# A wide self-attention stage: DMAs of sixteen rows, LayerNorm three batches ahead, output projection two behind

## The chip, the core and the metric

The kernel runs on one core of a Trainium2 chip. The metric is the device time of one execution in microseconds. TensorE (PE) multiplies matrices into eight PSUM banks, VectorE (DVE), ScalarE (ACT) and GpSimd (POOL) compute elementwise, and SyncE (SP) issues the DMAs. Each engine takes its instructions in program order, and semaphores written into the kernel hold them back.

## The reference

Four transformer layers act one after another on `x` of 16 batches x 256 tokens x 128 channels. The stage at hand is the first half of layer 1's attention block, a self-attention with 16 heads of width 32, cut here to what it computes:

```python
x = _ln(xx, ln1_g, ln1_b)                       # kept in XA
xn = _ln(x, lnx_g, lnx_b); yn = _ln(x, lny_g, lny_b)
q = einsum('bsc,hcd->bhsd', xn, wq); k, v = (same from yn)
a = softmax(einsum('bhsd,bhtd->bhst', q, k) * D ** (-0.5), axis=-1)
a = a * mask                                    # keys later than the query stay
o = einsum('bhst,bhtd->bhsd', a, v)
x_out = x + o @ li1_w + li1_b
```

The mask comes after the softmax, so the denominators are sums over all keys and the numerators sums over the masked ones.

## The kernel before

The whole program is one launch; each stage is a function that loops over the 16 batches and ends at a barrier. The change lies in `wide_self_attention` alone, called once as stage `own1` (it also deletes functions that nothing calls, `bank_uses`, `lend_attention` and `cross_attention`). The stage keeps all data in SBUF.

A batch `n` is done in four slots, one for each group of four heads. In slot `gr`:

- PE writes the scores of four heads into four banks (L1222 adds the maxima's shift, L1227 multiplies k by q). ACT takes their exponentials (L1125) into `prob`. POOL copies the diagonal blocks under the mask (L1059), then adds the two halves of the keys (L1065, "sums" below). PE multiplies by V (numerators) and by ones (denominators), both at L1233, one slot later. Each head's denominator thereby comes out 32 times, on its 32 partitions. ACT copies numerators and denominators to `Oraw` (L1132, `raw_heads`).
- For the next batch, PE computes the scores once more in bf16 for their maxima (L1204), two rounds in each slot, rounds 0 to 7, each into the banks FA and FB; DVE reduces both (L977). After round 7 DVE spreads the maxima (L984), PE transposes them (L1213, `shift`), ACT copies them (L1120); the next batch's scores wait for that.
- Slot 1 also holds the next batch's values (PE L1193 and L1195, DVE L970, ACT L1115), slot 2 the transposition of the normalised tokens of `n+2` (PE L1174, ACT L1104 and L1105), slot 3 their q, the end of the batch their k (PE L1187, DVE L966, ACT L1111).

The banks FA and FB are shared by rounds, values, transposition, q, k, shift and the output projection `out` (FB). The order of their uses is written out in the lists `fa` and `fb` (`bank_order`); each use waits until the engine that empties the bank has done the use before it.

The LayerNorm of batch `n+2` is spread over DVE's slots in five steps (`ln(0)` to `ln(4)`: statistics, L204, L211, statistics, apply L197). POOL computes the reciprocal standard deviations for it (`ln_pool`, L157 to L162), the first in slot 0, the second in slot 1.

The normalisation by the denominators of batch `n-1` goes over SP: four DMAs gather one row of each head out of `Oraw` into `sums` (L950, issued as ACT fills them), DVE takes the reciprocals (L990) in slot 1, four DMAs of 128 KB spread them over the partitions into `shared` (L941), POOL multiplies (L1071) at the end of slot 2, ahead of slot 3's masks, PE projects (L1259) at the batch's end, behind the shift, and DVE adds the residual (L995, `final`), which POOL has summed with the bias (L1085).

`per_batch` writes the first `apart` batches and the last three out and puts those between into a loop of two batches a turn.

## Time and profile before

| | us |
|---|---|
| median of 3 runs | 2741.2 |
| lowest and highest | 2740.14, 2746.59 |
| the profiled execution | 2736.59 |
| its span, first to last instruction | 2734.8 |
| PE busy in the span | 1983.2 (73%) |
| DVE, POOL, ACT busy | 1678.0, 1015.8, 941.8 |
| mean granted clock of PE | 0.86 |

The profiled execution is one run of its own; its span leaves out what lies before the first and after the last instruction. The stage lies between about 904 and 1434.7 us of the span. Busy times count an instruction from start to end; idle time in brackets is that of the engine before the instruction, with what ended it.

### The profile page before, as it was taken

The page shows a single profiled execution, that of the slowest core. Times are in us where ns is not written, and L with a number is a line of the kernel's source. Part 1 is how long each engine was busy: PE and PEld are TensorE (multiplying, and loading weights), DVE is VectorE, ACT ScalarE, POOL GpSimd, SP SyncE. Part 2 cuts the span into 40 slices and gives each one's busy share as a digit, 9 for nine tenths or more (in the row PEclk, how much of TensorE's full clock was granted, in tenths as well). Part 3 has the DMA queues.
Part 4 walks back from the last instruction along what each step waited for, and adds up shares of the span by engine and source line. Part 5 has one row for each costly group of instructions (what it writes and reads, how often), then busy time and mean ns, then how long its engine had stood idle before and what let it go on. Part 6 is the DMA issues. An engine that isn't in the chain of part 4 may idle for free. (4 is left out here: it accounts for less than half of the span.)

```text
span 2734.8 us, 52914 instructions
## 1 busy us (share of the span) xinstructions
PE 1983.2 (73%) x17181; PEld 1291.4 (47%) x17188; DVE 1678.0 (61%) x4320; ACT 941.8 (34%) x1961; POOL 1015.8 (37%) x1781
## 2 busy tenths in 40 slices
PE   3888867649997677777638798987777222599856
PEld 1555534336665344444327466676544111377632
DVE  3666657654444555655503599835676666588759
ACT  0433323222221444444414344541133243355421
POOL 3343321020000577777644344453210345344310
PEclk8999978859999899998869799999888555599959
DMA  4000000000000000011100000000000000000000
GB/s 123 2 0 0 1 1 1 1 0 1 0 0 27 9 17 16 16 18 19 18 16 0 11 1 0 1 0 31 1 1 0 0 0 0 1 1 0 1 4 27
DMA packets 21386, 25.15 MB, mean 9 GB/s; under 512 B 3168, under 2 KB 17184, under 8 KB 21152
## 3 DMA queue, kind: packets, MB, share of 16 engines
q1 hardware_dynamic: 21280, 23.79, 3.6%
q8 instruction: 60, 0.98, 0.1%
q14 instruction: 46, 0.38, 0.0%
HBM read 13.04 MB, written 2.10 MB: 6 GB/s over the span
## 5 line engine op out<-in xcount | busy, mean ns | idle before, releaser
L977 DVE TENSOR_REDUCE negmax<-bank 128x2 f32<-128x512 f32 x256 | 164.5, 685 | 101.7 <-PE bank L1204 101.4
L1913 POOL TENSOR_TENSOR E<-E,recips 128x512 f32<-128x512 f32 x128 | 133.8, 1045 | 236.9 <-DVE recips L1872 236.8
L1065 POOL TENSOR_TENSOR prob<-prob 128x256 f32<-128x256 f32 x256 | 192.4, 781 | 0.0
L1125 ACT ACTIVATE prob<-bank 128x512 f32<-128x512 f32 x256 | 132.1, 603 | 134.5 <-PE bank L1227 134.5
L378 POOL TENSOR_SCALAR_AFFINE_SELECT prob<-prob 128x256 f32<-128x256 f32 x256 | 99.8, 406 | 206.9 <-ACT prob L419 206.9
L306 DVE TENSOR_REDUCE negmax<-bank 128x2 f32<-128x512 f32 (+1 forms) x192 | 123.7, 687 | 75.5 <-PE bank L480 75.5
L2056 PE MATMUL bank<-KX,xT 128*128 128x512 f32 x256 | 145.1, 651 | 22.5 <-ACT KX L1967 18.5
L419 ACT ACTIVATE prob<-bank 128x384 f32<-128x384 f32 x256 | 106.3, 496 | 140.7 <-PE bank L506 140.7
L160 POOL TENSOR_SCALAR veps<-mv 128x2 f32<-128x2 f32 x160 | 35.3, 221 | 320.7 <-DVE mv L191 318.1
L162 POOL TENSOR_TENSOR rstd<-veps,minus_half 128x2 f32<-128x2 f32 x192 | 136.9, 713 | 16.0
L1977 ACT ACTIVATE E<-E 128x512 f32<-128x512 f32 x128 | 80.7, 630 | 156.9 <-DVE E L1864 156.7
L2470 DVE TENSOR_TENSOR gated<-silu,bank 128x256 f32<-128x256 f32 x144 | 60.5, 420 | 120.7 <-ACT silu L2495 120.7
L157 POOL TENSOR_SCALAR veps<-mv 128x2 f32<-128x2 f32 x32 | 6.4, 201 | 327.8 <-DVE mv L191 325.4
L2073 PE MATMUL bank<-VO,PT 128*128 128x128 f32 x1024 | 124.5, 275 | 0.0
L2758 PE MATMUL bank<-identh,ints_b 128*128 128x128 bf16 x128 | 16.5, 311 | 148.5 <-ACT ints_b L2724 148.5
L648 DVE TENSOR_REDUCE negmax<-bank 128x8 f32<-128x512 f32 x128 | 82.6, 688 | 65.2 <-PE bank L805 57.4
L2495 ACT ACTIVATE silu<-bank 128x256 f32<-128x256 f32 x144 | 55.1, 382 | 190.9 <-PE bank L2512 190.9
L2073 PEld LDWEIGHTS bank<-VO,PT 128*128 128x128 f32 x1024 | 119.2, 192 | 0.0
L1059 POOL TENSOR_SCALAR_AFFINE_SELECT prob<-prob 128x256 f32<-128x256 f32 x256 | 97.3, 405 | 46.6 <-ACT prob L1125 42.0
L1861 DVE TENSOR_REDUCE nm<-bank 128x8 f32<-128x512 f32 x128 | 87.3, 682 | 40.7 <-PE bank L2056 36.6
L2528 PE MATMUL bank<-weights_first,gated 128*128 128x128 f32 (+1 forms) x576 | 100.6, 297 | 0.0
L1981 ACT ACTIVATE PT<-bank 128x512 f32<-128x512 f32 x128 | 76.3, 596 | 69.8 <-PE bank L2063 68.8
(345 smaller groups left out, 5279.6 us busy)
## 6 DMA issues: line engine op xcount, KB each, us to landing
shared<-recips SPq DMA_DIRECT2D x64, 128.0 KB
out_x<-X SPq DMA_DIRECT2D x16, 128.0 KB, 1.8
row_tile<-in_rows SPq DMA_DIRECT2D x1, 1792.0 KB, 13.7
weights_first<-in_L_w SPq DMA_DIRECT2D x3, 512.0 KB, 5.8
sums<-Oraw SPq DMA_DIRECT2D x64, 4.0 KB
ctxT<-in_ctxT SPq DMA_DIRECT2D x2, 256.0 KB, 9.6
weights_first<-in_L_w SPq DMA_DIRECT2D x2, 256.0 KB, 5.1
weights_second<-in_L_w SPq DMA_DIRECT2D x2, 256.0 KB, 2.8
```

The costliest lines, as they stand in the source:

```text
L162: pool.tensor_tensor(out=buf.rstd[k][:, :], in0=buf.veps[k][:, :], in1=buf.minus_half[:, :], op=ALU.pow).then_inc(rstd, 1)
L306: dve.tensor_reduce(negmax[:, qt, :].rearrange("p (g j) -> p g j", g=G)[:, g0:g0 + nh, 2 * jp + odd], bank[:, 0:512].rearrange("p (h k) -> ...
L378: pool.affine_select(out=b[:, 0:3:2, :], in_=b[:, 0:3:2, :], compare_op=ALU.is_ge, fill=0.0, base=0, pattern=[[0, 2], [1, P]], channel_mul ...
L419: act.activation(prob[h % (2 * HG)][:, :], SC[h % HG][:, 0:SW], ACT.Exp, scale=cfg.scale).then_inc(s.exp_done, 1)
L977: dve.tensor_reduce(negmax[:, qt, :].rearrange("p (g j) -> p g j", g=G)[:, g0:g0 + 2, 2 * jp + odd], two_groups(bank), AX_X, ALU.max, nega ...
L1059: pool.affine_select(out=b[:, 4:6, :], in_=b[:, 0:4:3, :], compare_op=ALU.is_gt, fill=0.0, base=0, pattern=[[0, 2], [-1, P]], channel_mult ...
L1065: pool.tensor_tensor(out=exps[:, 0:T], in0=exps[:, 0:T], in1=exps[:, T:2 * T], op=ALU.add).then_inc(s.summed, 1)
L1125: act.activation(prob[h % (2 * HG)][:, 0:512], SC[h % HG][:, :], ACT.Exp, scale=cfg.scale).then_inc(s.exp_done, 1)
L1913: pool.tensor_tensor(out=by_head(E[u]), in0=by_head(E[u]), in1=recips[u][:, :].unsqueeze(2).to_broadcast([P, HU, TC]), op=ALU.mult).then_i ...
L2056: pe.matmul(S[u % 2][:, :], g.xT[p][:, qt * P:(qt + 1) * P], KX[p][:, c, :], start=True, stop=True).then_inc(s.s_full, 1)
L2073: last = pe.matmul(OB[:, qt * P:(qt + 1) * P], PT[2 * qt + c][:, k, :], VO[p][:, 4 * c + k, :], start=c == 0 and k == 0, stop=c == 1 and k ...
L2528: last = pe.matmul(Y[p][:, t * P:(t + 1) * P], prob[u % 3][0:r, t * P:(t + 1) * P], w2, start=(u == 0 and t == 0), stop=(u == U - 1), skip ...
```

## The change

The gathers take 16 rows of `Oraw` (each denominator four times) instead of 4, so `sums` and `recips` have 64 rows, and each DMA of `shared` reads 16 rows and writes each 8 times instead of 4 rows 32 times. DVE's LayerNorm works on `n+3` instead of `n+2`, with a third one in the prologue; POOL's second rstd moves to slot 2. DVE's reciprocals move behind the values, the apply step `ln(4)` between rounds 5 and 6. POOL multiplies at the end of the batch, behind slot 3's sums, and adds residual and bias of `n-1` in slot 1. PE projects batch `n-2` in slot 1, between rounds 1 and 2, and DVE's `final` of `n-2` stands between the same rounds. ACT waits for the normalised heads of `n-2` before it overwrites their numerators. The first three batches are written out.

```diff
@@ -897,7 +881,8 @@
 
 def wide_self_attention(nc, g, name, cfg):
 
-    D = cfg.D
+    D, COPIES = cfg.D, 4
+    ROWS_OF = HG * COPIES
     rounds = [(qt, jp, g0) for qt in range(2) for jp in range(2) for g0 in (0, 2)]
     NR = len(rounds)
     maxima_in = {slot: [2 * slot, 2 * slot + 1] for slot in range(G)}
@@ -906,8 +891,8 @@
                     ("q", 2), ("max7", 1), ("k", 2), ("shift", 1)],
                     first=[("x", 0), ("q", 0), ("k", 0), ("x", 1), ("q", 1), ("k", 1)] + [(e, 0) for e in top]
                     + [("shift", 0), ("v", 0)])
-    fb = bank_order([(e, 1) for e in top[0:3]] + [("v", 1)] + [(e, 1) for e in top[3:7]]
-                    + [("q", 2), ("max7", 1), ("k", 2), ("out", -1)],
+    fb = bank_order([(e, 1) for e in top[0:2]] + [("out", -2), ("max2", 1), ("v", 1)] + [(e, 1) for e in top[3:7]]
+                    + [("q", 2), ("max7", 1), ("k", 2)],
                     first=[("q", 0), ("k", 0), ("q", 1), ("k", 1)] + [(e, 0) for e in top] + [("v", 0)])
     with ExitStack() as ctx:
         s = sem_space(nc, ctx, name, LN_SEMS + " a_full a_free b_full b_free negmax_ready scores_ready exp_done "
@@ -920,7 +905,7 @@
         blocks = [x[:, :].rearrange("p (b q) -> p b q", q=P) for x in prob]
         Oraw = sb("Oraw", [P, 3 * G, T])
         oT, shared = two("oT", [P, G, T]), two("shared", [P, G, T])
-        sums, recips = sb("sums", [H, T]), sb("recips", [H, T])
+        sums, recips = sb("sums", [COPIES * H, T]), sb("recips", [COPIES * H, T])
         negmax, negmax4 = sb("negmax", [P, NT, H]), sb("negmax4", [P, NT, HG, SLOT], BF16)
         negmaxT = two("negmaxT", [P, T], BF16)
         row = [slice(SLOT * j, SLOT * (j + 1)) for j in range(HG)]
@@ -939,7 +924,8 @@
                 sp.wait_ge(s.recip_done, n + 1)
                 for gr in range(G):
                     sp.dma_start(shared[p][:, gr, :],
-                                 recips[HG * gr:HG * (gr + 1), :].unsqueeze(1).to_broadcast([HG, SLOT, T])
+                                 recips[ROWS_OF * gr:ROWS_OF * (gr + 1), :].unsqueeze(1).to_broadcast(
+                                     [ROWS_OF, P // ROWS_OF, T])
                                  ).then_inc(s.shared, 16)
 
             def body(n, p):
@@ -947,9 +933,10 @@
                     share(n - 1, 1 - p)
                 for gr in range(G):
                     sp.wait_ge(s.o_free, G * n + gr + 1)
-                    sp.dma_start(sums[HG * gr:HG * (gr + 1), :], Oraw[0:P:SLOT, 2 * G + gr, :]).then_inc(s.gathered, 16)
-
-            per_batch(sp, lambda: None, body, lambda: share(B - 1, 1))
+                    sp.dma_start(sums[ROWS_OF * gr:ROWS_OF * (gr + 1), :], Oraw[0:P:P // ROWS_OF, 2 * G + gr, :]
+                                 ).then_inc(s.gathered, 16)
+
+            per_batch(sp, lambda: None, body, lambda: share(B - 1, 1), apart=3)
 
         SHARES = 16 * G
 
@@ -1005,9 +992,10 @@
                     maxima(0, i)
                 spread(0)
                 values(0, 0)
-
-            def body(n, p):
-                steps = ln_steps(dve, s, g, cfg, n + 2, p) if has(n, 2) else []
+                front_vector(dve, s, g, cfg, 2, 0)
+
+            def body(n, p):
+                steps = ln_steps(dve, s, g, cfg, n + 3, 1 - p) if has(n, 3) else []
                 nx, nxx = has(n, 1), has(n, 2)
 
                 def ln(k):
@@ -1022,18 +1010,20 @@
                 top(0)
                 ln(0)
                 top(1)
+                if has(n, -2):
+                    final(n - 2, p)
                 ln(1)
                 top(2)
-                if has(n, -1):
-                    reciprocals(n - 1)
                 ln(2)
                 if nx:
                     values(n + 1, 1 - p)
+                if has(n, -1):
+                    reciprocals(n - 1)
                 top(3)
                 ln(3)
-                top(4)
+                top(4, 5)
                 ln(4)
-                top(5, 6)
+                top(6)
                 if nxx:
                     project(n + 2, p, "q")
                 top(7)
@@ -1041,14 +1031,13 @@
                     spread(n + 1)
                 if nxx:
                     project(n + 2, p, "k")
-                if has(n, -1):
-                    final(n - 1, 1 - p)
 
             def epilogue():
+                final(B - 2, 0)
                 reciprocals(B - 1)
                 final(B - 1, 1)
 
-            per_batch(dve, prologue, body, epilogue)
+            per_batch(dve, prologue, body, epilogue, apart=3)
 
         @block.gpsimd
         def _(pool):
@@ -1067,35 +1056,44 @@
 
             def normalise(n, p):
                 pool.wait_ge(s.shared, SHARES * (n + 1))
+                if has(n, -2):
+                    pool.wait_ge(s.b_full, fb("out", n - 2) + 1)
                 for gr in range(G):
                     pool.tensor_tensor(out=oT[p][:, gr, :], in0=Oraw[:, G * p + gr, :], in1=shared[p][:, gr, :],
                                        op=ALU.mult).then_inc(s.heads_normed, 1)
 
+            def residual(n, p):
+                if has(n, -2):
+                    pool.wait_ge(s.b_free, fb("out", n - 2) + 1)
+                pool.tensor_tensor(out=g.resb[p][:, :, :], in0=tokens(cfg.residual, n),
+                                   in1=cfg.bias.unsqueeze(1).to_broadcast([P, NT, C]),
+                                   op=ALU.add).then_inc(s.bias_added, 1)
+
             def body(n, p):
                 for gr in range(G):
                     for j in range(HG):
                         mask(n, HG * gr + j)
-                    if gr == 0 and has(n, 2):
-                        ln_pool(pool, s, g, 0, n + 2, twice=True)
+                    if gr == 0 and has(n, 3):
+                        ln_pool(pool, s, g, 0, n + 3, twice=True)
                     for j in range(HG):
                         add_keys(n, HG * gr + j)
-                    if gr == 0:
-                        if has(n, -2):
-                            pool.wait_ge(s.b_free, fb("out", n - 2) + 1)
-                        pool.tensor_tensor(out=g.resb[p][:, :, :], in0=tokens(cfg.residual, n),
-                                           in1=cfg.bias.unsqueeze(1).to_broadcast([P, NT, C]),
-                                           op=ALU.add).then_inc(s.bias_added, 1)
-                    if gr == 1 and has(n, 2):
-                        ln_pool(pool, s, g, 1, n + 2)
-                    if gr == 2 and has(n, -1):
-                        normalise(n - 1, 1 - p)
+                    if gr == 1 and has(n, -1):
+                        residual(n - 1, 1 - p)
+                    if gr == 2 and has(n, 3):
+                        ln_pool(pool, s, g, 1, n + 3)
+                if has(n, -1):
+                    normalise(n - 1, 1 - p)
 
             def prologue():
-                for m in range(2):
+                for m in range(3):
                     ln_pool(pool, s, g, 0, m, twice=True)
                     ln_pool(pool, s, g, 1, m)
 
-            per_batch(pool, prologue, body, lambda: normalise(B - 1, 1))
+            def epilogue():
+                residual(B - 1, 1)
+                normalise(B - 1, 1)
+
+            per_batch(pool, prologue, body, epilogue, apart=3)
 
         @block.scalar
         def _(act):
@@ -1128,6 +1126,8 @@
             def raw_heads(n, gr, p):
                 act.wait_ge(s.pv_done, G * n + gr + 1)
                 wait(act, s.gathered, 16 * G * n)
+                if has(n, -2):
+                    act.wait_ge(s.heads_normed, G * (n - 1))
                 numerators, denominators = G * p + gr, 2 * G + gr
                 act.activation(Oraw[:, numerators:denominators + 1:denominators - numerators, :],
                                O[gr % 2][:, :].rearrange("p (b q) -> p b q", b=2), ACT.Copy).then_inc(s.o_free, 1)
@@ -1160,7 +1160,7 @@
                 if has(n, 1):
                     shift(n + 1, 1 - p)
 
-            per_batch(act, prologue, body, lambda: raw_heads(B - 1, G - 1, 1))
+            per_batch(act, prologue, body, lambda: raw_heads(B - 1, G - 1, 1), apart=3)
 
         @block.tensor
         def _(pe):
@@ -1278,11 +1278,16 @@
                     before = slot > 0 or has(n, -1)
                     at = (n, slot - 1, p) if slot else (n - 1, G - 1, 1 - p)
                     mine = maxima_in[slot] if nx else []
-                    for i in mine[0:1]:
-                        maxima(n + 1, i, 1 - p)
+                    if slot != 1:
+                        for i in mine[0:1]:
+                            maxima(n + 1, i, 1 - p)
                     if before:
                         numerators(*at)
+                    if slot == 1 and has(n, -2):
+                        out(n - 2, p)
                     if slot == 1 and nx:
+                        for i in mine[0:1]:
+                            maxima(n + 1, i, 1 - p)
                         values(n + 1, 1 - p)
                     if slot == 2 and nxx:
                         transposed(n + 2, p)
@@ -1301,518 +1306,14 @@
                     project(n + 2, p, "k", "b")
                 if nx:
                     shift(n + 1)
-                if has(n, -1):
-                    out(n - 1, 1 - p)
 
             def epilogue():
                 numerators(B - 1, G - 1, 1)
                 denominators(B - 1, G - 1)
+                out(B - 2, 0)
                 out(B - 1, 1)
 
-            per_batch(pe, prologue, body, epilogue)
...
+            per_batch(pe, prologue, body, epilogue, apart=3)
```

## Rows read from the trace of the kernel before

**Rows 1.** Table of stretches: length, busy time (instructions) per engine, clock, DMA share.

```profile
1094.90:1126.14 31.24, 23.84 (x248) 13.77 (x248) 18.27 (x37) 13.73 (x27) 23.37 (x42) 0.89 0.10 17
904.39:931.90 27.51, 20.26 (x209) 11.07 (x208) 16.19 (x34) 15.02 (x27) 19.71 (x37) 0.92 0.01 2
1338.36:1371.39 33.03, 19.06 (x232) 11.10 (x230) 13.17 (x20) 11.52 (x22) 22.22 (x41) 0.82 0.10 18
1341.86:1347.72 5.86, 5.01 (x55) 2.17 (x57) 4.74 (x6) 3.17 (x7) 5.78 (x11) 1.00 0.01 2
1347.72:1358.05 10.33, 7.00 (x110) 3.76 (x110) 6.68 (x11) 6.24 (x12) 6.50 (x12) 1.00 0.21 29
1371.39:1434.70 63.31, 19.86 (x233) 13.40 (x232) 4.75 (x5) 11.14 (x21) 23.53 (x42) 0.69 0.10 17
```

**Rows 2.** Waits of the stage: total us, times, longest.

```profile
POOL oT L1071 <- DMA shared<-recips: 137.7, 16, 22.9
```

**Rows 3.** Timeline of one batch: start us, us, engine, line, operation [idle before].

```profile
1116.61 0.38 ACT L1120 ACTIVATE negmaxT<-bank 128x256 bf16<-128x256 bf16 x1 [0.38 <-PE bank L1213]
...
1117.74 2.05 PE L1259 MATMUL bank<-weights_second,oT 128*128 128x128 f32 x16 [1.18 <-POOL oT L1071]
...
1119.72 0.39 PE L1222 MATMUL bank<-negmaxT,sel_head 32*128 32x512 bf16 x4
...
1119.95 0.42 DVE L995 TENSOR_TENSOR A<-bank,resb 128x256 f32 x1 [2.77 <-PE bank L1259]
...
1123.22 0.39 PE L1222 MATMUL bank<-negmaxT,sel_head 32*128 32x512 bf16 x4 [0.23 <-ACT prob L1125]
...
1124.73 3.90 POOL L1065 TENSOR_TENSOR prob<-prob 128x256 f32<-128x256 f32 x4
...
1126.14 1.73 DVE L990 RECIPROCAL recips<-sums 16x256 f32<-16x256 f32 x1
...
1126.28 1.12 PE L1193 MATMUL bank<-weights_second,yT 128*128 128x512 f32 x2 [0.59 <-DVE negmax L977]
...
1129.80 0.39 PE L1222 MATMUL bank<-negmaxT,sel_head 32*128 32x512 bf16 x2
...
1134.75 0.70 DVE L197 TENSOR_SCALAR xn<-XA,mv,rstd 128x128 f32 x2 [1.40 <-POOL rstd L162]
...
1135.60 0.68 PE L1174 MATMUL bank<-ident,xn 128*128 128x128 f32 x2 [2.93 <-DVE xn L197]
1136.06 2.77 POOL L1065 TENSOR_TENSOR prob<-prob 128x256 f32<-128x256 f32 x4
...
1137.59 0.61 PE L1222 MATMUL bank<-negmaxT,sel_head 32*128 32x512 bf16 x2
...
1140.42 1.29 DVE L977 TENSOR_REDUCE negmax<-bank 128x2 f32<-128x512 f32 x2 [1.02 <-PE bank L1204]
```

**Rows 4.** A LayerNorm of the prologue as a stretch; timeline of the stage's start and end.

```profile
869.13:874.66 5.53, 4.31 (x10) 2.82 (x10) 3.30 (x14) 1.02 (x2) 1.90 (x4) 0.50 0.00 1
...
906.39 1.29 DVE L977 TENSOR_REDUCE negmax<-bank 128x2 f32<-128x512 f32 x2 [2.91 <-PE bank L1204]
...
1367.68 3.79 PE L1259 MATMUL bank<-weights_second,oT 128*128 128x128 f32 x16 [10.13 <-POOL oT L1071]
...
1400.45 1.48 POOL L1059 TENSOR_SCALAR_AFFINE_SELECT prob<-prob 128x256 f32<-128x256 f32 x4
...
1427.59 2.76 POOL L1071 TENSOR_TENSOR oT<-Oraw,shared 128x256 f32<-128x256 f32 x4 [22.92 <-DMA shared<-recips]
```

**Rows 5.** SP's issues of shared (min/median/max ns), DMA list (KB, us to landing), a stretch.

```profile
L941 SPq DMA_DIRECT2D shared<-recips x4: 582/2100/3906, 1096.7 to 1101.9; - x4
...
out_x<-X SPq DMA_DIRECT2D x16, 128.0 KB, 1.8
...
1409.46:1427.50 18.04, 0.00 (x0) 0.00 (x0) 0.00 (x0) 0.00 (x0) 0.00 (x0) 0.53 0.17 29
```

**Rows 6.** Table of stretches: the granted clock behind an idle.

```profile
1104.30:1110.50 6.20, 5.90 (x54) 3.32 (x54) 2.58 (x4) 3.12 (x7) 3.29 (x6) 0.52 0.20 36
```

More of the change, by code:

```diff
@@ L65, in wait_apart @@
     eng.nop(nofuse=True)
-def bank_uses(front, middle, tail):
-    def before(step, m, k):
-        if step == "tail":
-            done = m + 1 if isinstance(m, int) and m == B - 1 else m + 2
-            return (front + middle) * done + tail * m + k
-        ahead = front if step == "middle" else 0
-        if isinstance(m, int) and m == 0:
-            return ahead + k
-        return (front + middle) * m + tail * (m - 1) + ahead + k
-    return before
 def bank_order(events, first=None):
@@ L1309, in epilogue @@
                 denominators(B - 1, G - 1)
+                out(B - 2, 0)
                 out(B - 1, 1)
-            per_batch(pe, prologue, body, epilogue)
-def lend_attention(nc, ctx, g):
-    sb, two = scratch(nc, ctx)
-    g.qT, g.qh = two("qT", [P, 8 * T]), two("qh", [P, 8 * T], BF16)
-    g.kmask, g.kmaskh = two("kmask", [P, G * T]), two("kmaskh", [P, G * T], BF16)
-    g.V, g.ctxb = two("V", [P, H * (64 + 1)]), two("ctxb", [CC, 2, TC])
-    g.osb, g.oT = sb("osb", [P, NT * H * 64]), sb("oT", [P, 8 * T])
-    g.prob = [sb(f"prob{i}", [P, 512]) for i in range(3)]
-    g.negmax, g.negmax4 = sb("negmax", [P, NT, H]), sb("negmax4", [P, NT, 1, H], BF16)
-    g.negmaxT, g.recip16 = two("negmaxT", [P, T], BF16), sb("recip16", [P, NT, H])
```

425 lines of the change are left out of this document (removed).

## The prediction

> **What bounds the kernel now.** Read first where the second self-attention stage lies: it runs from 904 to 1434.7 us of a span of 2734.8, some 19% of it, and no other stage is touched. The table of stretches shows one batch of its loop: 31.24 us, in which PE is busy 23.84, GpSimd 23.37, DVE 18.27 and ACT 13.73, so no engine is full [rows 1]. The waits say what fills the rest: GpSimd's multiply L1071 waits 137.7 us in 16 times for the DMAs of `shared` [rows 2]. The timeline of one batch says which of these is on the path. I count from the start of the scores of slot 0 (1119.72): slot 1 starts at 3.5, slot 2 at 10.1, slot 3 at 17.9, the next batch at 31.24 [rows 3]. GpSimd idles 7.25 us in slot 3, but PE, DVE and ACT go on with rounds 6 and 7 of the maxima, q, k and the shift; only after the shift (ACT L1120, 1116.61 + 0.38) does PE stand, as the projection starts at 1117.74 (PE had waited 1.18) and takes 2.05, and the scores behind it begin at 1119.72 instead of some 0.1 after the shift, 1117.07: 2.65 us on the path [rows 3]. The second stop is in slot 2: DVE's apply L197 waits 1.40 for GpSimd's rstd, PE's transposition waits 2.93 for it, and round 5 of the maxima, PE's next but one step, waits for ACT's copies of it, so that slot 3 can't begin before 1137.59 [rows 3]. So the loop is one chain PE - DVE - ACT through eight rounds of maxima, with two inserts.
>
> At the end of the stage the same DMAs are bare. Batch 14 takes 33.0 us although its LayerNorms and projections are gone, and batch 15 to the end of the stage 63.3 [rows 1]: PE stands 10.13 before the projection, which then runs 3.79 (half clock); batch 15's slot-3 masks stand at 1400.45 behind the next multiply; the last one waits from the issue at 1409.46 until 1427.59 [rows 4].
>
> **The DMAs.** Per batch four DMAs of `shared` are issued and the data are there 18.1 us after the first issue (1409.46 to 1427.59, no engine busy meanwhile) [rows 4, 5]. Their issues take from 0.58 to 3.91 us [rows 5]: two are cheap, the third and fourth stand until about one earlier DMA is through, so one costs 3.9 us, 0.12 us for each of 32 one-KB rows if its 128 rows lie on four engines. The DMA share of 0.17 of 16 engines in this stretch is 2.7 engines [rows 5], which fits few engines. A 128 KB DMA with 128 rows on the outside, `out_x`, lands in 1.8 us [rows 5]. With 16 rows on the outside I take 32 rows per engine for all four DMAs, 32 x 0.12 + 1.8 = 5.7 us to the landing of the last; from below 1.8 + three issues of 0.6 = 3.6, from above 18.1. The value is nearer to the lower end because the `out_x` row is. The Trainium skill, "DMA: Bandwidth & Descriptors", section "Why a DMA increments its semaphore by 16 and not by 1", says that a DMA uses the largest number of engines up to 16 that divides the outermost sizes of both sides: four before, sixteen after. The slow issues agree with four; no run yet shows the sixteen. The gathers grow from 4 to 16 rows, one row per engine; SP issues one in 0.50 when its queue is free, and I leave that. The reciprocal handles 64 partitions instead of 16 with the same 256 elements each; I leave its 1.73, from below 0 more, from above a second pass of 1.73, which would lie on the path (20 us in all).
>
> **A steady batch after the change, from the same rows** [rows 3]. Slot 0 as now: 0 to 3.50 (the scores of slot 1 wait for exps). It loses only waits that cost nothing.
> Slot 1 becomes longer, as `out(n-2)` and `final` are put between rounds 1 and 2. Scores to 4.75, numerators (their masks, wanted from 2.1 on, are done by then) to 5.6, projection 2.05 to 7.6, DVE's `final` (0.42) from 7.75 to 8.2, its LayerNorm step (0.6) beside PE's round 2, the two maxima of 1.29 from 8.7 to 10.0, PE's value products (1.12 each, overlapping) to 12.0, ACT's copy from 12.1 to 12.7, round 3 at 12.75, scores of slot 2 at 12.85. DVE meanwhile does the next step L211 (1.0), its copy of V to 12.0 and the reciprocal to 13.75, which delays its maxima of round 3 to 13.7-15.0. Slot 1 thus takes 9.35 instead of 6.6: +2.8. Queued behind `final`'s new wait on DVE are only LayerNorm step 1 and round 2, and PE waits for both; that is this sum.
> Slot 2: the LayerNorm of n+2 is already there, as it is made three ahead. Round 4 at 15.05, DVE's statistics (0.75) and maxima to 17.0, transposition at 16.45 without the wait of 2.93, ACT's two copies to 18.0, round 5 at 18.05, scores of slot 3 at 18.15. The slot takes 5.3 instead of 7.8: -2.5.
> Slot 3: GpSimd now makes the second rstd after slot 2's sums: exps of slot 2 from 14.2, masks 14.9 to 16.8, sums (2.77) to 19.6, rstd (0.2 + 0.7) to 20.6. DVE, free at 19.8 after round 5, waits for it, applies (0.70) to 21.4 and does round 6 to 22.65. Now round 6 ends at 1140.42 + 1.29, 21.99: +0.66. From there on everything is as now, 9.25, less the 2.65 of the projection. The new batch is 22.65 + 9.25 - 2.65 = 29.25 us: 2.0 less. Check: batch 0 of the trace, which has no multiply, projection or reciprocal, takes 27.5, 0.6 of it a longer slot 0 behind ACT's table load [rows 1]; 26.9 + 2.8 - 0.3 = 29.4.
> GpSimd: slot 3's masks 20.6 to 22.2, sums to 25.0, the four multiplies (2.77) to 27.8, and its next masks are wanted at 29.25 + 2.1. The shares are asked for at 13.8 and there at 19.5. So its idle 7.25 is gone, and I price the multiply at nothing while 3.5 us of slack hold; without it, each us of delay goes into slot 1's numerators. The residual sum moves one slot, hidden in the same slack. ACT's added wait for the normalised heads of n-2 is met at 27.8 of the batch before. SP is moved past nothing: it issues the shares at 13.8 ahead of the gathers, which ACT fills from 13.4 on; the wait of 1.2 for gathered rows has 5 us more room.
>
> **The sum over the stage.** Prologue: one more LayerNorm on DVE and GpSimd. The one in the trace takes 5.5 us, DVE stood 2.91 before its first maxima [rows 4], and a late rstd holds the first masks; 5.5 - 2.9 and 0.3 for these make +2.9, less 0.3 in batch 0: +2.6. Batch 1 has neither projection nor `final` in slot 1: -2.0 - 3.0 = -5.0. Batches 2 to 13, 12 x 2.0 = -24. Batch 14: now 33.0; slot 0 3.5, slot 1 5.86 + 2.4, then as now from slot 2 to the shift, 10.3 [rows 1]: 22.1, with 0.5 for the reciprocal 22.6, -10.4. Batch 15 is GpSimd's (masks and sums 4.26 each slot): its sums end at 20.9, gather and reciprocal as now, shares asked for at 25.7, there at 31.4, multiply 2.8, projection 3.8 at half clock, last sum: 38.3 instead of 63.3, -25.0 (12.4 of it the faster DMA). Total -61.8. The profiled execution ran 2736.6, 4.6 under the median of three; 2736.6 - 61.8 = 2674.8, and from the median 2679.4. I forecast 2679 us.
>
> **Rivals.**
> *The inserts cost more* (20%). GpSimd's four sums take 3.90 instead of 2.77 in slot 0, beside DVE's reciprocal and LayerNorm [rows 3]. If those of slot 2 do too, the second rstd is 1.1 later, and with the transposition at its present 0.68 a batch takes 1.4 more: 12 x 1.4 = 17, 2696. Against it: DVE does maxima out of PSUM then.
> *Sixteen rows don't spread* (7%). Shares asked for at 13.8 land at 31.9, the multiply ends at 34.7, numerators of the next slot 1 start 2.2 late: 31.45 a batch, no gain in the loop (12 x 0.2 = +2), and 12.4 fewer at the end: 62 - 26 - 12 leaves 24 less than now, with 4 for the first batches' waits 20, 2721.
> *PE's clock stays low* (5%), the case on the slower side. The clock is 0.52 after PE stood 2.9 us in slot 2 [rows 6]. If the rounds with a projection and `final` between them leave PE too idle and slots 1 and 2 run at half clock, the projection takes 3.79, value products 2.0 each, scores 2.2: 1.7 + 1.8 + 1.0 + rounds, transposition and sums 1.5 = 6.0 per batch, x 12 = 72 against 62: 2751. It turns slower from 5.2 us a batch. Against it: I find no gap over 1.6 us, and batch 14's slot 1 and the slots behind it, which have gaps up to 1.7, have clock 1.00 [rows 1]. The Trainium skill, "TensorE: Matmul & The Clock Gate", section "A second HAM failure mode: psum-queue depth-cycling", reports a kernel whose clock went back and forth through short idles alone; that would be this case, and by it I keep the 5%.
>
> **Chances and range.** Forecast 68%, rivals 20, 7 and 5%. The forecast's own range is 2666 to 2694 (a batch 28.2 to 30.4, the landing 3.6 to 8). The range 2662 to 2706 leaves the last two rivals outside. A measurement tells 0.3%, 8 us: faster 0.95, same 0.01, slower 0.04.
>
> **What would show it.** Right: a loop period near 29.3; GpSimd's wait for `shared` gone except for one in the epilogue of about 6 us; SP's four share issues in some 2.4 us; transposition without a wait for `xn`; DVE's apply waiting about 1 us for rstd; scores directly behind the shift; slot 1 at 9.4. Wrong: a period at 31, a DMA wait at the batch's end, clock 0.5 in slot 1.

## The result: 22 us less, where 62 were forecast

The changed kernel takes 2719.05 us (median of 4 runs, 2712.14 to 2720.73), the kernel before, beside it, 2741.5. The ratio is 0.991 [0.9888, 0.9932], an interval clear of 1: faster, as forecast, but by 0.9% where the forecast 2679 means 2.3%, and the time lies outside the range of 2662 to 2706. The number is close to the 2721 of the rival in which the sixteen rows do not spread, but the DMAs below show that this did not happen.

Both stages cut at the same event, from PE's first transposition to that of the next stage. First the kernel before, then the changed one; in each the stretch ahead of the stage, the stage, the stretch behind it (columns as in [rows 1]).

```profile
0.00:869.18 869.18, 683.26 (x6881) 430.40 (x6881) 493.74 (x1199) 248.66 (x615) 180.84 (x422) 0.90 0.04 12
869.18:1438.52 569.34, 381.05 (x3969) 222.95 (x3969) 288.31 (x569) 220.60 (x417) 370.28 (x654) 0.87 0.09 16
1438.52:2734.80 1296.28, 918.86 (x6333) 638.09 (x6340) 895.95 (x2554) 472.50 (x929) 464.69 (x705) 0.83 0.01 4
```

```profile
0.00:872.60 872.60, 687.65 (x6880) 432.55 (x6881) 493.39 (x1199) 248.97 (x615) 181.13 (x422) 0.91 0.04 12
872.60:1425.90 553.30, 396.19 (x3968) 229.39 (x3969) 290.12 (x569) 219.53 (x417) 359.88 (x654) 0.86 0.09 18
1425.90:2719.00 1293.10, 917.38 (x6340) 637.83 (x6340) 894.49 (x2554) 472.50 (x929) 467.93 (x705) 0.83 0.01 4
```

The stage lost 16.0 us, the rest of the program is the same within 3.4. In the stage PE executes as many matmuls as before and is busy 15.1 us longer: the same work at a lower clock.

Where the 16.0 us come from, by the starts of slot 0's exponentials in the two traces:

| part of the stage | before | after | measured | forecast |
|---|---|---|---|---|
| prologue and batch 0 | 64.1 | 78.1 | +14.0 | +2.6 |
| batch 1 | 31.32 | 30.72 | -0.6 | -5.0 |
| batches 2 to 13 | 375.1 | 376.2 | +1.1 | -24 |
| batch 14 | 33.7 | 24.7 | -9.0 | -10.4 |
| batch 15 and end | 65.0 | 43.5 | -21.5 | -25.0 |

What was removed is gone. The waits of the changed kernel for `shared` (total us, times, longest) are one, against 137.7 us in 16 times [rows 2]:

```profile
POOL oT L1062 <- DMA shared<-recips: 10.6, 1, 10.6
```

SP's issues (shortest, median and longest ns) no longer stand, against a median of 2100 and a longest of 3906 in [rows 5]:

```profile
L926 SPq DMA_DIRECT2D shared<-recips x64: 586/654/769, 960.1 to 1411.7; - x64
```

And the last landing as a stretch, against 18.04 us at a DMA share of 0.17 [rows 5], with the timeline's row behind it:

```profile
1409.66:1414.98 5.32, 0.00 (x0) 0.00 (x0) 0.00 (x0) 0.00 (x0) 0.00 (x0) 0.50 0.52 99
```

```profile
1414.98 2.77 POOL L1062 TENSOR_TENSOR oT<-Oraw,shared 128x256 f32<-128x256 f32 x4 [10.61 <-DMA shared<-recips]
```

One landing of 5.32 us is left bare, at the end; GpSimd's idle of 10.61 ahead of the multiply also holds what comes before the issue at 1409.66, the last gather and the reciprocal among it. In the loop nobody waits for `shared`, yet the loop gained nothing. Its mean batch is 31.35 us, with slots of 3.4, 9.7, 5.1 and 13.1, where the forecast had 3.5, 9.35, 5.3 and 11.1. Slot 3 is what is wrong. Here is its start in two batches of the changed kernel, first batch 7, then batch 9 (timeline: start us, us, engine, line, operation [idle before]).

```profile
1158.17 0.71 POOL L146 TENSOR_TENSOR rstd<-veps,minus_half 128x2 f32<-128x2 f32 x1
...
1158.99 0.71 DVE L181 TENSOR_SCALAR xn<-XA,mv,rstd 128x128 f32 x2 [1.04 <-POOL rstd L146]
...
1159.88 1.29 DVE L964 TENSOR_REDUCE negmax<-bank 128x2 f32<-128x512 f32 x2 [0.18 <-DVE xn L181]
...
1161.22 1.99 PE L1187 MATMUL bank<-xT,weights_second 128*128 128x256 f32 x8 [2.03 <-DVE negmax L964]
...
1222.26 3.78 PE L1187 MATMUL bank<-xT,weights_second 128*128 128x256 f32 x8 [2.03 <-DVE negmax L964]
...
1226.80 0.61 PE L1204 MATMUL bank<-kT,qT 32*128 32x256 bf16 x4 [0.76 <-ACT qT L1109]
```

DVE's apply (L181) waits 1.04 for GpSimd's rstd, as forecast, and the maxima of round 6 stand behind it. So PE stands 2.03 ahead of q (L1187). Before, it stood at most 0.71 there in the loop. In batch 7 q then takes 1.99, in batch 9 it takes 3.78: half clock. Everything behind it is on the chain (q, ACT's copy, round 7, k, shift), and slot 3 takes 11.45 in the one and 15.34 in the other. In batches 0 to 12, all that have this apply, PE stands 2.02 to 2.71 ahead of q, and q takes 1.99 in two of them, 2.93 in one and 3.4 to 3.8 in ten.

Batch 9's and batch 7's stretches of 6.62 us ahead of q, and the 10.4 us from q on, in the same order:

```profile
1215.64:1222.26 6.62, 3.68 (x55) 1.93 (x55) 3.83 (x7) 3.57 (x7) 6.42 (x13) 0.95 0.29 66
1154.60:1161.22 6.62, 3.67 (x54) 1.92 (x55) 3.83 (x7) 3.57 (x7) 6.42 (x13) 1.00 0.29 66
...
1222.20:1232.60 10.40, 9.17 (x30) 5.63 (x30) 2.69 (x6) 2.16 (x4) 4.64 (x7) 0.53 0.01 2
1161.20:1171.60 10.40, 8.47 (x90) 5.33 (x94) 5.08 (x12) 4.59 (x9) 6.07 (x11) 1.00 0.01 2
```

Ahead of q PE did the same in both (3.68 and 3.67 us busy). Behind it the granted clock is 0.53, nearly all of the stretch at the lower of the clock's two levels (1.2 GHz), or 1.00, all of it at the upper (2.4 GHz). The 0.95 ahead of batch 9's q says that the clock fell while PE was still idle.

### The profile page after: what moved, and what is told of

Read it like the earlier page. It is cut to its first block and busy times, and to the rows that moved or that the text cites. A ratio compares the mean times of both kernels' runs of the same rounds, so it can differ in the third digit from the quotient of the medians.

```text
span 2719.0 us, 52740 instructions
## 1 busy us (share of the span) xinstructions
PE 2001.2 (74%) x17188; PEld 1299.8 (48%) x17188; DVE 1678.0 (62%) x4320; ACT 941.0 (35%) x1961; POOL 1008.9 (37%) x1781
## 5 line engine op out<-in xcount | busy, mean ns | idle before, releaser
L1054 POOL TENSOR_TENSOR prob<-prob 128x256 f32<-128x256 f32 x256 | 179.2, 733 | 0.0
L1362 DVE TENSOR_REDUCE nm<-bank 128x8 f32<-128x512 f32 x128 | 87.2, 681 | 39.1 <-PE bank L1557 34.9
L1204 PE MATMUL bank<-kT,qT 32*128 32x256 bf16 x512 | 54.3, 289 | 61.2 <-DVE negmax L964 30.5
```

Of the source, the lines that this page charges most:

```text
L1054: pool.tensor_tensor(out=exps[:, 0:T], in0=exps[:, 0:T], in1=exps[:, T:2 * T], op=ALU.add).then_inc(s.summed, 1)
```

## Experiments

Theory T: the late rstd holds round 6, the idle ahead of q lets the clock fall, and the slow q, round 7 and k are on the path. Rivals: GpSimd's added load alone makes the batch long; or the projection in slot 1 does. The runs e1 to e4, e5 to e8 and e9 to e12 were timed on three chips, each beside the kernel before, whose median there was 2743.56, 2743.9 and 2742.77. The runs stand here by subject and not by number.

### The apply behind round 6

```diff
-                top(4, 5)
+                top(4, 5, 6)
                 ln(4)
-                top(6)
```

> The changed kernel, but DVE does its LayerNorm apply step behind round 6 instead of ahead of it. Theory A (the second rstd comes late, DVE's apply holds round 6 back, PE stands 2.0 to 2.3 us ahead of the q projection, and its clock falls just there, where q, round 7 and k are all on the path): slot 3 falls from 13 to 15 us to about 10.5, with clock 1.00 in it, a batch to 28.5 or less; 12 to 13 batches x 2.5 to 3.5 gives about 2680 (2672 to 2692). Theory B (the clock falls because PE is thinly used in all of slots 1 to 3; the gap ahead of q is not what decides): only the wait itself and the apply go, some 1.4 us a batch, with half-clock batches as before: 2700. Theory C (the apply must be paid somewhere, e.g. before the copy of q): no change, 2716 to 2720.

Measured 2673.34 us (2670.16 to 2674.0), ratio 0.9738 [0.9719, 0.9758]. Two rows of this kernel's timeline, the values in slot 1 and q in slot 3 of the same batch, and then a stretch from each of the two places:

```profile
1171.90 2.08 PE L1192 MATMUL bank<-weights_second,yT 128*128 128x512 f32 x2 [1.66 <-DVE negmax L964]
...
1185.26 1.99 PE L1186 MATMUL bank<-xT,weights_second 128*128 128x256 f32 x8 [0.59 <-DVE negmax L964]
```

```profile
1183.00:1191.00 8.00, 6.15 (x52) 3.64 (x48) 5.21 (x9) 3.86 (x7) 7.83 (x15) 1.00 0.01 4
1171.90:1179.00 7.10, 7.10 (x44) 3.03 (x48) 5.29 (x8) 1.59 (x3) 2.54 (x4) 0.57 0.15 21
```

PE stands 0.59 ahead of q, the clock is 1.00, and slot 3 takes 10.0 in every batch of the loop. No instruction was taken away, GpSimd has the same load, and 39 to 46 us are gone, so the load is not the cause. The half clock has moved to slot 1 of most batches, behind an idle of 1.66, where it costs less: slot 1 takes 9.4 to 12.2. Of the value products of batches 2 to 13, eight are slow here and one in the changed kernel.

### The second rstd ahead of slot 2's sums

```diff
+                    if gr == 2 and has(n, 3):
+                        ln_pool(pool, s, g, 1, n + 3)
                     for j in range(HG):
                         add_keys(n, HG * gr + j)
-                    if gr == 2 and has(n, 3):
-                        ln_pool(pool, s, g, 1, n + 3)
```

> The changed kernel, but GpSimd makes its second rstd in slot 2 ahead of that slot's sums (2.77 us) instead of behind them. Order of DVE as in the changed kernel. Theory A: the apply no longer waits 1.3 us, round 6 comes 1.3 us earlier, PE's gap ahead of q shrinks from 2.1 to 0.8 us, and the clock stays 1.00 in slot 3 in most batches: slot 3 at 10.2 to 11.5, total about 2690. Theory B: 1.3 us a batch and no more, 2702.

Measured 2689.91 (2687.21 to 2701.35), 0.9813 [0.9784, 0.9843]. The apply waits for rstd no more (3.9 us in the whole stage, 20.4 in the changed kernel) but still delays round 6. Slot 3 takes 10.6 to 12.9, and q is slow in seven of 13 batches, where I had expected most to be fast. Batch 7's apply and q, then 6.60 us ahead of q in batch 5, whose q took 1.99, and in batch 7, both behind an idle of 1.3:

```profile
1136.25 1.11 DVE L181 TENSOR_SCALAR xn<-XA,mv,rstd 128x128 f32 x2
...
1138.89 3.68 PE L1187 MATMUL bank<-xT,weights_second 128*128 128x256 f32 x8 [1.30 <-DVE negmax L964]
```

```profile
1071.10:1077.70 6.60, 4.24 (x70) 2.01 (x58) 4.85 (x9) 4.17 (x9) 6.27 (x14) 1.00 0.36 76
1132.29:1138.89 6.60, 4.25 (x71) 2.02 (x59) 4.85 (x9) 4.17 (x9) 6.27 (x14) 1.00 0.37 76
```

An idle of 1.30 is enough, in some batches. A shorter wait gives back part of the time; taking the apply out of round 6's way as well gives more.

### The idle filled, with the wait left

In slot 3 PE makes the numerators three times instead of once; the repeats write the same values.

```diff
                     if before:
                         numerators(*at)
+                    if slot == 3 and nxx:
+                        numerators(*at)
+                        numerators(*at)
```

> The changed kernel, but PE does slot 3's numerators three times over (same operands, same result), so that the gap ahead of q is filled with 1.7 us of useless matmuls. No wait is taken away: q still follows round 6. Theory A: the clock stays 1.00 in slot 3, q takes 1.99 instead of 3.4 to 3.8 and k 1.99 in every batch; slot 3 is 11.4 in all batches, 2 us a batch less in the mean, total about 2695 in spite of more work. Theory B or one without the clock: no gain, or a loss of up to 1 us a batch, 2716 to 2730.

Measured 2701.14 (2699.42 to 2703.93), 0.9841 [0.9818, 0.9863]. Timeline:

```profile
1147.44 2.16 PE L1233 MATMUL bank<-prob,V 128*32 128x128 f32 x48
1148.55 0.70 DVE L181 TENSOR_SCALAR xn<-XA,mv,rstd 128x128 f32 x2 [1.49 <-POOL rstd L146]
1149.44 1.29 DVE L964 TENSOR_REDUCE negmax<-bank 128x2 f32<-128x512 f32 x2 [0.18 <-DVE xn L181]
1150.78 1.99 PE L1187 MATMUL bank<-xT,weights_second 128*128 128x256 f32 x8 [1.18 <-DVE negmax L964]
```

This separates the two parts of T. The wait for rstd is there as before; PE merely does useless work in part of it, and stands 0.7 to 1.4 us ahead of q. q takes 1.99 in every batch and slot 3 11.4 to 12.0: more work, and 11 to 18 us less time. The clock is therefore a cause of its own. What wait and apply cost together at full clock is slot 3's 11.4 against 10.0 in the first experiment; the second experiment's batches with a fast q, which have the apply but not the wait, take 10.7 to 11.1, so the two share the 1.4.

The return is less than the gain in slot 3, because the half clock turns up in slot 1, which was not changed. This is the row of the same batch as above:

```profile
1136.25 1.89 PE L1193 MATMUL bank<-weights_second,yT 128*128 128x512 f32 x2 [1.66 <-DVE negmax L964]
```

The value products are slow in eight of batches 2 to 13 here and in one of the changed kernel, behind the same idle of 1.36 to 1.76 us. So the length of the idle alone does not decide.

### The projection back at the batch's end

First with the late apply, and two batches behind as in the changed kernel:

```diff
-    fb = bank_order(... + [("out", -2), ("max2", 1), ("v", 1)] + ... + ("k", 2)],
+    fb = bank_order(... + [("v", 1)] + ... + ("k", 2), ("out", -2)],
...
+                if has(n, -2):          # DVE, behind project(n + 2, p, "k")
+                    final(n - 2, p)
...
+                if has(n, -2):          # PE, behind shift(n + 1)
+                    out(n - 2, p)
```

> e1 with the output projection of n-2 and DVE's final put back to the batch's end, behind the shift; all else (multiply at the end, two behind, reciprocal behind the values) as in e1. The prediction priced the projection in slot 1 at 2.8 and its removal from the end at 2.65, so by its sum no difference: 2673. Theory A: between rounds 1 and 2 it also leaves PE gaps (0.74 and 1.66 us) and so half clock in slot 1; without them slot 1 is 6.6, slot 3 12.6, a batch 27.7: 12 x 1.4 = 17 less than e1, 2657.

Measured 2640.2 (2638.4 to 2644.57), 0.9622 [0.9607, 0.9637], the best kernel of the study. I had expected 2673 or 2657; slot 1 and slot 3 came out 0.7 and 0.5 us a batch shorter than in the lower of the two. One batch and some nine batches as stretches, and then q and the projection in its timeline:

```profile
1154.34:1180.80 26.46, 21.48 (x250) 12.49 (x248) 18.39 (x37) 13.62 (x26) 22.46 (x42) 1.00 0.11 22
1016.09:1260.06 243.97, 198.50 (x2288) 114.76 (x2288) 169.12 (x325) 125.89 (x241) 208.28 (x380) 1.00 0.11 22
```

```profile
1161.41 1.99 PE L1186 MATMUL bank<-xT,weights_second 128*128 128x256 f32 x8 [0.59 <-DVE negmax L964]
...
1168.12 2.05 PE L1258 MATMUL bank<-weights_second,oT 128*128 128x128 f32 x16 [0.67 <-DVE kT L953]
```

The clock is 1.00 throughout. The slots take 3.4, 5.9, 5.0 and 12.1: the projection costs 12.1 - 10.0 = 2.1 us at the end, and 9.7 - 5.9 = 3.8 in slot 1 at full clock. It takes 2.05 in either place; in slot 1 DVE's `final` (0.42) and round 2 come behind it.

Then the same with the apply early, as in the changed kernel, to complete a square:

> The changed kernel with the output projection and final back at the batch's end (as e8), but the apply step left ahead of round 6. Fourth corner of the square of the two places (changed 2719, e1 2673, e8 2640). If the two faults are independent: 2719 - 33 = 2686. If the gap ahead of q alone makes the clock fall in slot 3 (theory A), the fall is still there: slot 3 13.5 to 17, 2680 to 2690. If it took both, the gap and a PE already thinly used in slot 1 (theory B), slot 3 rises over e8 only by the wait and the apply, 1.4: 2640 + 17 = 2657.

Measured 2705.42 (2698.03 to 2708.17), 0.9868 [0.9853, 0.9883], 15 us above the highest figure that I had expected. The changed kernel was run again beside it:

> The changed kernel itself once more, as the standard for this set: 2719 with a spread of some 8 us, as its slot 3 takes 11.4, 13 or 15 us by where the clock falls. Both theories say the same here.

Measured 2712.53 (2709.32 to 2717.58), 0.9892 [0.9877, 0.9907]: the first result holds. The timeline of the kernel with the projection at the end and the apply early, and one batch of it as a stretch:

```profile
1142.46 0.70 DVE L181 TENSOR_SCALAR xn<-XA,mv,rstd 128x128 f32 x2 [2.42 <-POOL rstd L146]
...
1144.70 3.52 PE L1187 MATMUL bank<-xT,weights_second 128*128 128x256 f32 x8 [3.40 <-DVE negmax L964]
```

```profile
1190.45:1221.18 30.73, 22.97 (x248) 13.56 (x248) 17.77 (x37) 13.63 (x26) 22.45 (x42) 0.94 0.10 19
```

| medians, us | projection in slot 1 | at the end |
|---|---|---|
| apply ahead of round 6 | 2712.5 | 2705.4 |
| apply behind round 6 | 2673.3 | 2640.2 |

With the apply early the move of the projection gives 7, with the apply late 33. The move takes 3.8 us out of slot 1 and adds 2.1 behind the shift, 1.7 less. With the apply early 1.4 of these go into its wait, 2.42 for rstd instead of 1.04: GpSimd comes to rstd no sooner, as it works without an idle from the masks of slot 0 on. With the apply late the whole 1.7 is kept, and slot 1's half clock is gone too. The upper row was timed on one chip, the two kernels of the lower row on two others; the kernel before differs between the three by 1.1 us.

### What is left in slot 1

Three more kernels on slot 1. With the late apply, the denominators of slot 0 moved to fill PE's idle behind the projection (`denominators(*at[0:2])` ahead of `maxima`, and not after):

> e1 (apply behind round 6), and in slot 1 PE does the denominators of slot 0 between round 2 and the value products instead of behind them; their sums are long done then, nothing waits for more. PE stands 1.66 us there in e1, and in most batches its clock is half in the value products and what follows (slot 1 at 10.6 to 12.2 instead of 9.4 to 9.7). Theory A carried on (a gap of 1.7 us on PE at a place where PE is on the path is what costs): 0.64 of the gap is filled, fewer batches fall to half clock, slot 1 at 9.4 to 9.7 in most: 12 x 0.9 = 11 less than e1, 2662. If the clock in slot 1 is set by something else (the whole batch's load): 2673 as e1.

Measured 2675.01 (2669.91 to 2677.48), 0.9741 [0.9726, 0.9757]: no gain. 0.64 us of work was too little: the value products are still slow in five of batches 2 to 13, up to 2.08 for two, and now in batch 1 too, which takes 27.6 instead of 25.0. With the late apply, and the numerators of slot 0 made three times there (`numerators(*at)` twice more):

> e1 with slot 1's numerators done three times over between round 2 and the value products (same operands, same result): 1.7 us of useless matmuls where PE stands 1.66 us for round 2 of DVE. e6 put 0.64 us there and gained nothing. If half clock in slot 1 follows from PE's gaps there: slot 1 is 9.7 in all batches instead of 9.7 to 12.2, 10 us less than e1, 2663. If it doesn't depend on that gap: 2673, or up to 2680 by the work added.

Measured 2666.59 (2660.6 to 2672.86), 0.972 [0.97, 0.974]: slot 1 takes 9.7 in all batches of the loop and the value products 1.13 for two. Timeline:

```profile
1173.49 1.13 PE L1192 MATMUL bank<-weights_second,yT 128*128 128x512 f32 x2 [0.21 <-DVE negmax L964]
```

So useless work paid again, by some 7 us: batches 2 to 13 of the profiled executions take 339.3 against 346.3. The medians alone would not show it, as the intervals of the two ratios overlap. And in the best kernel the reciprocals moved back ahead of the values (`reciprocals(n - 1)` behind `top(2)` instead of behind `values`):

> e8 with DVE's reciprocals ahead of ln(2) and the copy of the values, where the kernel before has them, instead of behind them. e7, which has them there, shows slot 1 at 6.75 where e8 shows 5.92. If the place of the reciprocals is the reason: slot 1 6.75, a batch 0.5 to 0.8 longer, 2640 + 9 = 2649; the shares come 1 to 2 us earlier, which nothing needs. If the reason is the residual or the rstd on GpSimd: 2640.

Measured 2641.8 (2634.38 to 2645.65), 0.9628 [0.9611, 0.9645]: the same as without the move.

### The DMAs alone

The kernel before, with sixteen rows in gathers and shares and nothing else of the change:

```diff
-        sums, recips = sb("sums", [H, T]), sb("recips", [H, T])
+        sums, recips = sb("sums", [COPIES * H, T]), sb("recips", [COPIES * H, T])
```

and `ROWS_OF` in the two DMAs, as in the change.

> The kernel before with the sixteen-row gathers and shares alone. The shares then land 5.3 us after their first issue (as in the changed kernel) instead of 18.1. Theory A and B alike (the DMA part carries the gain, the rest of the change gives it back in part): in the loop GpSimd's wait of 7.3 goes, which brings the projection 0.45 us forward, x 13 = 6; batch 14 loses its stop of 10.1, batch 15 its 9.9, the end of the stage 12.8: 39 less than before, 2702. Theory D (the DMA part is worth only the bare end, 12.8): 2728. The clock behind the 2.9 us gap in slot 2 stays 0.5 in both.

Measured 2686.07 (2677.45 to 2693.78), 0.9794 [0.9773, 0.9816]: alone this part gives some twice what the whole change gives. I had expected 2702. The mean of batches 2 to 13 went from 31.26 to 29.43, 1.8 us where I had expected 0.45. The timeline, and one batch as a stretch:

```profile
1122.85 0.70 DVE L197 TENSOR_SCALAR xn<-XA,mv,rstd 128x128 f32 x2 [0.36 <-POOL rstd L162]
...
1123.70 0.43 PE L1176 MATMUL bank<-ident,xn 128*128 128x128 f32 x2 [1.89 <-DVE xn L197]
```

```profile
1110.06:1139.28 29.22, 22.72 (x250) 13.29 (x248) 18.01 (x36) 13.63 (x26) 22.49 (x41) 0.94 0.11 20
```

GpSimd's wait for `shared` had been what made rstd late in slot 2: with it gone the apply waits 0.36 instead of 1.40 and PE's transposition 1.89 instead of 2.93 [rows 3].

And the changed kernel with four rows again, the reverse:

```diff
-    D, COPIES = cfg.D, 4
+    D, COPIES = cfg.D, 1
```

> The changed kernel with the old four-row gathers and shares. The first rival of the prediction, turned round: shares land 18 us after their first issue, after GpSimd has reached the multiply at the batch's end, so GpSimd waits there some 6 us and the masks of the next slot 0 come up to 3 us late; the end of the stage is 12.8 longer. If that holds: 2719 + 13 + 12 x 1 = about 2744, no faster than before. If the placing three ahead and two behind hides the slow DMAs as it seems made to, only the 12.8 at the end are lost: 2732.

Measured 2767.59 (2757.52 to 2771.36), 1.0076 [1.0051, 1.01]: slower than the kernel before, and than the 2744 that I had expected at most. The wait for `shared`, moved to the batch's end, is still there 15 times, and the next batch's numerators stand behind it. From batch 15 to the end of the stage it takes 29 us longer than the changed kernel, where I had counted one landing, 12.8. Waits of this kernel, then its timeline:

```profile
POOL oT L1062 <- DMA shared<-recips: 105.1, 15, 9.0
```

```profile
1235.29 2.78 POOL L1062 TENSOR_TENSOR oT<-Oraw,shared 128x256 f32<-128x256 f32 x4 [7.24 <-DMA shared<-recips]
1238.02 1.49 POOL L1048 TENSOR_SCALAR_AFFINE_SELECT prob<-prob 128x256 f32<-128x256 f32 x4
1239.75 0.66 PE L1233 MATMUL bank<-prob,V 128*32 128x128 f32 x8 [2.22 <-POOL prob L1048]
```

### The kernel before with sixteen rows, the LayerNorm three ahead and a late apply

`apart=3`, `ln_steps(..., n + 3, 1 - p)` and `top(4, 5, 6)` ahead of `ln(4)` on top of the sixteen rows; the multiply stays in slot 2 and the projection of `n-1` at the batch's end.

> The kernel before with the sixteen rows (e4) and the LayerNorm three batches ahead, its apply step behind round 6. Multiply, residual, projection, final and reciprocal stay where they were. If the parts add up: e4's slot 0 3.4 and slot 1 6.75, slot 2 as in the changed kernel 5.1, slot 3 as in e1 10.0 with the projection's 2.6 on top: 27.85 a batch against 29.35 in e4, x 12 = 18, less 3 for the longer prologue: 2671. It beats e1 (29.1 a batch) if moving the projection into slot 1 costs more (slot 1 at 10.6 in e1 against 6.75) than it saves at the batch's end (2.65). If instead the gap ahead of the transposition only moves and the clock falls elsewhere: 2686 as e4.

Measured 2651.12 (2645.85 to 2652.3), 0.9653 [0.9637, 0.9669], a batch of 27.1 us, where I had expected 2671 and 27.85. So the DMAs are worth 57, the LayerNorm ahead with a late apply 35 more, and what still separates this kernel from the one at 2640 (multiply at the batch's end, projection two behind, the places of the residual, the second rstd and the reciprocals) 11 more. In the changed kernel the position of the apply and that of the projection took back 72 of the sum.

## Why the prediction was wrong, step by step

- **The DMAs: right.** 5.32 us to the landing (forecast 5.7), four issues in 2.77 (forecast 2.4). The Trainium skill, "DMA: Bandwidth & Descriptors", section "Why a DMA increments its semaphore by 16 and not by 1", has the number of engines follow from the outermost sizes; the busy share of 0.52 against 0.17, for the same bytes, agrees with it. One sign was set too low: the "about 6 us" of GpSimd's wait in the epilogue leaves out gather and reciprocal, which the sum itself has (sums to 20.9, shares at 31.4). It measured 10.6.
- **The reciprocal of 64 partitions: right.** 1.74 against 1.73.
- **Slots 0, 1 and 2: right at full clock.** 3.4, 9.7 and 5.3 against 3.5, 9.35 and 5.3. The rival in which GpSimd's sums in slot 2 stretch did not come: they take 2.78.
- **Slot 3: wrong, and this decides.** The working said that DVE, free at 19.8, waits for rstd, applies and ends round 6 at 22.65, and then "from there on everything is as now". It looked at when round 6 ends and not at what PE does until then. PE's idle ahead of q grew from 0.35 [batch of rows 3] to 2.0 or more. With its claim "I find no gap over 1.6 us" the prediction contradicts its own sum: q cannot start before round 6's maxima are read. At full clock slot 3 is 11.44 instead of 11.1, and the whole batch 29.8 instead of 29.25, which over 12 batches is 7 us. The other 1.5 us per batch, 18 us, are half clock. This is net of batch 13, which has no apply any more, as there is no n+3, and takes 27.6; the sum counted it like the others.
- **The prologue and batch 0: wrong by 11.4 us, in part by the same cause.** 5.4 are batch 0's slot 3, 15.4 against 10.0 with the late apply: the same fault. 5.0 are the prologue, 42.2 against 37.2 before, and not this fault. The last 1.0 is left over from batch 0's other slots.
- **Batch 1: wrong by 4.4 us.** Its slot 3 took 15.7, and 12.0 in the filled kernel, where the clock stayed up: 3.7 of the miss are half clock again.
- **Batch 14 and the end: right** in kind, 1.4 and 3.5 us short.
- **The clock rival** had the mechanism and the wrong place. It put the low clock in slots 1 and 2 and was kept at 5% on the strength of batch 14, which has no q. Its evidence against was taken from where the projection is, instead of from each wait that the change adds or lengthens. The Trainium skill, "TensorE: Matmul & The Clock Gate", section "A second HAM failure mode: psum-queue depth-cycling", reports a clock that goes back and forth through short idles. This case's trace agrees: behind an idle of 2.03 us q takes 1.99 in one batch and 3.78 in the other.
- **Half clock cost little before, and much now, because of its place.** Before, the idle of 2.93 was in slot 2, and what followed at 0.52 [rows 6] were mostly scores and numerators; q took 1.99 to 2.20 in the loop. Its price there is read from the kernel before with sixteen rows, which has the same order and an idle of 1.9: of its ten batches in the loop two stay at full clock and take 28.9, seven of the others 29.1 to 29.6 and one 30.5. In the changed kernel the batches take 29.8 at full clock and 31.0 to 34.9 otherwise. The change took the idle in slot 2 away and put another in front of the two projections on the chain.

The stretches of two batches of the kernel before with sixteen rows, one at full clock and one not:

```profile
1198.28:1227.17 28.89, 21.48 (x250) 12.48 (x248) 18.39 (x36) 13.63 (x26) 22.51 (x41) 1.00 0.10 20
1080.44:1110.06 29.62, 22.50 (x250) 13.57 (x248) 18.12 (x36) 13.63 (x26) 22.49 (x41) 0.94 0.10 20
```

The prologue's 5.0 us lie in its projections behind the first, which ran at half clock. Here is k, in the changed kernel and then in the kernel with the late apply:

```profile
878.93 3.78 PE L1187 MATMUL bank<-yT,weights_second 128*128 128x256 f32 x8 [0.71 <-DVE qT L953]
...
874.29 1.99 PE L1186 MATMUL bank<-yT,weights_second 128*128 128x256 f32 x8 [0.72 <-DVE qT L953]
```

The prologue is the same in both. Of the twelve profiled executions with three LayerNorms in it, six take 41.1 to 42.2 and six 37.2 to 37.4, with early and late applies among both. So the apply does not decide these 5 us, and what does is open.

The late apply makes a stage of 507.5 us, 61.9 less than before, which is the -61.8 of the forecast. That is no support for its slot 3: the two differ there by 1.1 us a batch, and slot 1 is longer in turn.

What decides whether the clock falls in a given batch is open: the traces show equal work ahead of q and both outcomes. That the idle has to do with it rests on the two filled kernels, in slot 3 and in slot 1.

## What to carry to other kernels

When a step is moved behind a later producer, work out not only when its consumer ends but how long PE stands for it and what PE does next: if the clock falls in an idle ahead of projections on the chain, the chain pays for it (slot 3 took 15.34 instead of 11.45). Look for an order in which the long step comes behind the next reduction that PE waits for; here that was one line and 39 us or more. And time each part of a bundled change by itself: here the best part alone gave 57 us and the bundle 22 to 30.

## What the runs showed of the hardware

- PE's clock fell behind idles of 1.30 and 2.03 us in some batches and not in others, with the same work ahead; ahead of q, behind 0.59, it never fell in the loop of any kernel. Added useless matmuls (1.3 us a batch) shortened the program by 11 us, though half clock then came more often in the next slot 1.
- DMAs of the same bytes took 18.0 us with four rows on the outside and 5.3 with sixteen; the issues that had stood 2.1 us in the median take 0.65.
- A reciprocal of 64 partitions takes as long as one of 16 (1.74 and 1.73 us).
- GpSimd's four sums of slot 0 took 3.90 in the kernel before [rows 3], and 2.8 to 2.9 in the loop of the changed kernel. The cause is open: the reciprocal alone is not it, as in the kernel before with sixteen rows they took 2.92 with the reciprocal running beside them.
